# A second weight product moved to another PSUM bank pair and ahead of the gate broadcasts

## What was changed

The W2 products of a pair are issued on TensorE before the gate broadcasts, not after them, and in all four pairs they go into pB; before, the fourth pair's went into pA. A helper `ln_pump_tr` is defined and not called.

```diff
+        def ln_pump_tr():
+            if can_tr(lnp["tr"]):
+                ln_tr(*lnq[lnp["tr"]])
+                lnp["tr"] += 1
...
-                w2pair = ("B0", "B1") if ep < 3 else ("A0", "A1")
-                w2view = pB if ep < 3 else pA
                 cw10 = em("tensor", mk_w(W1, "A0", e0), waits=wfe + bw("A0"), inc="sp")
                 cw11 = em("tensor", mk_w(W1, "A1", e1), waits=wfe + bw("A1"), inc="sp")
+                cw20 = em("tensor", mk_w(W2, "B0", e0), waits=wfe + bw("B0"), inc="sp")
+                cw21 = em("tensor", mk_w(W2, "B1", e1), waits=wfe + bw("B1"), inc="sp")
                 cgb0 = em("tensor", lambda t, e=e0: t.matmul(
...
                 bank["A0"] = bank["A1"] = ("sa", cse)
-                cw20 = em("tensor", mk_w(W2, w2pair[0], e0), waits=wfe + bw(w2pair[0]),
-                          inc="sp")
-                cw21 = em("tensor", mk_w(W2, w2pair[1], e1), waits=wfe + bw(w2pair[1]),
-                          inc="sp")
-                cu = em("vector", lambda v, e0=e0, w2view=w2view: v.tensor_tensor(
-                    HP[:, e0:e0 + 2, :], s1e[:, :, :], w2view[:, :, :], op=ALU.mult),
+                cu = em("vector", lambda v, e0=e0: v.tensor_tensor(
+                    HP[:, e0:e0 + 2, :], s1e[:, :, :], pB[:, :, :], op=ALU.mult),
                     waits=[("sa", cse), ("sp", cw20), ("sp", cw21)] +
                           ([state["hp_free"]] if ep == 0 else []), inc="sv")
-                bank[w2pair[0]] = bank[w2pair[1]] = ("sv", cu)
+                bank["B0"] = bank["B1"] = ("sv", cu)
```

## The program it belongs to

```python
out_shared = silu(xf @ ws1) * (xf @ ws2) @ ws3
probs = softmax(xf @ wr);  topk_w, topk_i = top_k(probs, 6)      # gate weights, normalised
h = silu(einsum('nc,eci->nei', xf, w1)) * einsum('nc,eci->nei', xf, w2)
out_routed = einsum('nei,eic,ne->nc', h, w3, w_full)             # w_full: gate weight of each expert
x = x + attention(xn) + out_shared + out_routed                  # xf = xn = layernorm(x)
```

## Where the time went without the edit

| what | value |
|---|---|
| time, median of 2 runs | 993.37 us (992.06 to 994.68) |
| the profiled execution: its time, and the span of its slowest core | 992.66 us, 991.1 us |
| spans of the 8 cores | 975.1 to 991.1 us |
| mean granted TensorE clock, median of each die | 0.880, 0.877 |
| TensorE matmul busy | 733.2 us, 74% |
| VectorE busy | 264.7 us, 27% |
| ScalarE busy | 285.8 us, 29% |
| chain that ended last, by engine | PE 54%, DMA 16%, ACT 12%, DVE 8%, issue 8% |

### Its profile

How to read it: one execution, slowest core, us unless ns; L and a number is a source line. 1 busy time by engine, 2 the same in 40 slices (tenths; PEclk the granted TensorE clock), 3 DMA queues, 4 the chain that set the end, 5 groups by cost and what they waited for, 6 DMA issues and landing times.

```text
span 991.1 us, 12014 instructions; the slowest of 8 cores (975.1 to 991.1 us)
## 1 busy us (share of the span) xinstructions
PE 733.2 (74%) x4126; PEld 336.4 (34%) x4192; DVE 264.7 (27%) x564; ACT 285.8 (29%) x476; POOL 96.1 (10%) x133
## 2 busy tenths in 40 slices
PE   1175646664999679787865978878999769589884
PEld 1122332343444234333322334334443324234331
DVE  2314332332220341153043024223310431330120
ACT  0133223220111361362243255332112441321211
POOL 4101121201001001100200200000011001001102
PEclk9996658765999898989988987977999889899998
DMA  5915656683005401710730630000025204403407
GB/s 97 166 35 85 86 76 74 73 120 64 1 1 117 116 22 26 188 43 1 170 84 1 124 110 22 1 2 1 1 37 122 96 1 88 126 0 70 101 5 165
DMA packets 48842, 67.40 MB, mean 68 GB/s; under 512 B 20880, under 2 KB 22928, under 8 KB 48784
## 3 DMA queue, kind: packets, MB, share of 16 engines
q0 software_dynamic: 34960, 33.06, 24.3%
q1 hardware_dynamic: 13824, 33.56, 10.2%
HBM read 66.11 MB, written 16.78 MB: 84 GB/s over the span
## 4 chain that ended last, share of the span: by engine, by line
PE 54%; DMA 16%; ACT 12%; DVE 8%; issue 8%; POOL 1%; DVEq 0%; ACTq 0%; SPq 0%; POOLq 0%
PE pA L776 12%; PE pK L842 6%; PE pQ L842 6%; DMA WinNat<-x 6%; PE pB L776 5%; PE pA L427 4%; DMA XF<-x 4%; PE pA L721 3%; PE pA L443 3%; PE pB L721 3%; DVE st_s L315 3%; PE ptT L211 2%; DMA WinNat<-w_in 2%; DMA out<-WinNat 2%; DVE HP L801 2%
## 5 line engine op out<-in xcount | busy, mean ns | idle before, releaser
L776 PE MATMUL pA<-XN,W 128*128 128x512 bf16 x621 | 168.0, 427 | 82.7 <-ACT s1e L793 64.9
L776 PEld LDWEIGHTS pA<-XN,W 128*128 128x128 bf16 x640 | 67.0, 108 | 174.5 <-issue 121.2
L865 POOL DMA_DIRECT2D osb<-x x32 | 27.2, 850 | 631.3 <-ACT osb L860 624.3
L776 PE MATMUL pB<-XN,W 128*128 128x512 bf16 x377 | 86.2, 380 | 0.7 <-issue 0.3
L211 PE MATMUL ptT<-ident,WinNat 128*128 128x128 bf16 x256 | 30.1, 301 | 65.7 <-DMA WinNat<-w_in 28.2
L743 DVE TENSOR_TENSOR HS<-HS,pB 128x512 bf16<-128x512 bf16 x16 | 10.5, 685 | 195.0 <-ACT HS L735 184.7
L842 PE MATMUL pQ<-W,HP 128*128 128x512 bf16 x252 | 61.4, 384 | 0.2
L842 PE MATMUL pK<-W,HP 128*128 128x512 bf16 x253 | 60.3, 379 | 0.3
L793 ACT ACTIVATE s1e<-pA 128x1024 bf16<-128x1024 f32 x32 | 32.8, 1025 | 87.7 <-PE pA L776 87.5
L776 PEld LDWEIGHTS pB<-XN,W 128*128 128x128 bf16 x384 | 35.6, 98 | 49.9 <-issue 10.2
L317 ACT ACTIVATE xn_tm<-XF 128x1024 bf16<-128x1024 f32 x32 | 33.7, 1053 | 59.4 <-DMA XF<-x 45.1
(11 more groups left out here) (139 smaller groups left out, 945.1 us busy)
## 6 DMA issues: line engine op xcount, KB each, us to landing
XF<-x SPq DMA_DIRECT2D x32, 512.0 KB, 4.5
osb<-x POOLq DMA_DIRECT2D x32, 256.0 KB, 4.5
out<-osb SPq DMA_DIRECT2D x32, 256.0 KB, 4.9
WinNat<-x POOLq DMA_DIRECT2D x32, 256.0 KB, 5.5
out<-WinNat SPq DMA_DIRECT2D x32, 256.0 KB, 3.0
WinNat<-w_in POOLq DMA_DIRECT2D x24, 256.0 KB, 5.6
W<-w POOLq DMA_DIRECT2D x16, 256.0 KB, 7.3
W<-w POOLq DMA_DIRECT2D x1, 2048.0 KB, 20.8
```

The lines of the kernel that those rows point to most:

```text
L776: ins = t.matmul(bview[bn], Wx[:, e, ci, :], XN[:, rb, ci, :], start=(ci == 0), stop=(ci == CI - 1))
L865: em("gpsimd", lambda g, seg=seg, r=r, q=q, Hh=Hh, dst=dst: g.dma_start(out=dst, in_=xv[seg, r, q][:, 512 * Hh:512 * (Hh + 1)], accum_op=A ...
```

## A guess before measuring

It took TensorE to be bounded by waits where the change acts, 64.9 us for the Silu. Late groups 17 us, early groups 4 us and earlier multiplies 1 to 2 us: about 22 us off 993.4, 971.5 us, range 963 to 984.

## Timing with the edit

New time over old: 0.9824, so faster.

The changed kernel takes 978.0 us (median of 11 runs) beside 994.82 us of the kernel before (10 runs). One of the 11 runs, 1013.84 us, fell into a slow state in which four cores show a clock of 0.81, and the comparison leaves it out. The means of the others are 977.5 and 995.0 us, a ratio of 0.9824 with a 95% interval of 0.9796 to 0.9853. The changed kernel is faster by 1.8%, some 17.5 us, and not certainly by 2%.

What follows compares the result with a forecast made beforehand.

Steps and rivals of the forecast that it cites:

- The cause: Fourth pair's W2 on TensorE: a late Silu freeing pA delays 16 matmuls; TensorE loses 64.9 us waiting for Silu.
- All of it lies on the path: After the fourth pair: the tail, its stores, next loads and layer norms follow from the gain, about 22 us in sum.
- A smaller term: Chains ending in a layer norm: broadcasts behind W2 let the multiply start 0.45 us earlier, 1 to 2 us.
- Late groups: Four groups with late Silu: next pA matmul 5.6 us earlier, about 4.3 us staying after a colder clock, 17 us.
- Early groups: Four groups with Silu on time: 0.79 us stall goes, broadcasts move, router exposed; 0.8 to 1.3 us each, 4 us.
- The way to the other side: All eight groups pay exposed multiply and router (2.2 us) and colder clock (1.2 us): about 1010 us; over 2% slower 0.03.

Runs made afterwards that it cites:

- the 8-row filler: The changed kernel with the fourth pair's second gate broadcast repeated, 5 times in early-Silu groups and 16 in late ones: 976.08 us, ratio 0.9812.

## Review

### Why the prediction was right in kind and too large by a quarter

The forecast was 971.5 us, a gain of 22 us, with a range of 963 to 984 us; the kernel took 978.0 us, a gain of 17.5 us. The range held and the direction was right. The chance of more than 2% faster was put a little above that of less than 2%; it came out at 1.8%.

**The cause was named rightly.** In the kernel before, the fourth pair's W2 products wait for a Silu that frees pA, and in four of the eight groups (the late groups) that Silu is late behind a layer norm step on ScalarE. With the bank alone changed the kernel took 981.65 us (ratio 0.9843), with the order alone 993.33 us (0.9983, whose interval holds 1): the main cause of the gain is W2's move to pB, which lets 16 matmuls run while the Silu is late. TensorE's wait for the Silu fell from 64.9 to 37.4 us.

**All of it lies on the path: right.** The stretches around the fourth pair, added up, fell by 16.5 us, and the mean span of the cores fell by 17.6 us. A smaller term, 1 to 2 us from multiplies that start earlier in the other pairs, is not shown. The stretches from first to fourth pair did fall, from 245.3 to 243.1 us, but in the same order with the router in pA, or with the 8-row filler, they took 245.0 and 245.2 us, and order alone gave nothing that its interval can tell.

**Late groups: 4.3 us each, 17 us in all, forecast; 15.6 us measured.** The forecast let the next group's shared products start 5.6 us earlier; it was 5.1 us as the mean of the cores, since the group that was read had a slower W2 run than most. It took 1.25 us off for a lower clock behind the wait that stays; it was 1.75 us (shared products 8.8 us, before 7.1). So 3.4 us stayed in each of three groups. The fourth, which hands over to the next segment, kept 5.5 us.

**Early groups (the other four): 4 us in all forecast; 1.0 us measured. This is the step that failed.** The text said that a stall of 0.79 us goes, that the gate broadcasts (0.45 us) move into the wait for the multiply, and that the router (0.94 us) is no longer hidden, which leaves 0.8 to 1.3 us each. These terms come to 0.3 us, so the range does not follow from them. They leave out that the shared products' own wait for the multiply, 1.0 us, goes too. Added up over the four groups, what follows the fourth pair did start 4.2 us earlier: 0.7 us in each of the two groups r = 0, 1.4 us in group r = 2 of segment 1, and 1.4 us in the last group. That this is the forecast's 4 us is in part luck.

What failed is that the step counted a lower clock for late groups only. In the groups r = 0, a new wait of 1.05 us and the router's 128 x 8 products were followed by the lower clock in two or three of the eight cores, where the shared products took 8.8 us rather than 7.1; the mean lost 0.5 us, and 0.15 us each stayed. Group r = 2 of segment 1 was taken for one like them, but its router waits for the layer norm's output (3.56 us before, 2.93 us after). Its shared products were slow already and became slower, 8.6 to 9.2 us, so that 0.85 us stayed. The last group of all did no better: its tail (the products with W3) began 1.4 us earlier and ended 0.2 us later. In the slowest core this tail begins like this (timeline, changed kernel):

```profile
946.13 1.01 PE L843 MATMUL pQ<-Ws,HS 128*128 128x512 bf16 x2 [2.51 <-DVE HP L811]
946.94 2.88 PE L843 MATMUL pQ<-W,HP 128*128 128x512 bf16 x8
949.66 0.59 PE L843 MATMUL pK<-Ws,HS 128*128 128x512 bf16 x2
950.09 1.89 PE L843 MATMUL pK<-W,HP 128*128 128x512 bf16 x8
```

The first ten products of the tail take some 3.7 us behind a wait of 2.51 us, the next ten 2.3 us. As the mean of the cores the first ten took 3.6 us, and 2.8 us before the change. That is half of the 1.6 us lost in this tail. Most of the rest are waits between its later products (1.1 us, before 0.5), which differ from core to core (0 to 2.9 us); their cause was not tested.

**The way to the other side was real, in part.** The text named a way to end slower: the multiply and the router exposed in all eight groups, 2.2 us, and a colder clock, 1.2 us. (Its 1010 us is a slip: eight times 3.4 us on 993.4 us makes 1020.6 us.) This did not turn the result, but it took a part of the gain. With the router written to pA, so that it waits for the Silu and no longer for the multiply, the changed kernel took 967.66 us (0.9722). With the router left where it is and useless full-size matmuls put into its wait, which keep the clock full and shorten no wait, it took 966.08 us (0.9709). Either cure is worth some 10 to 11 us of the changed kernel's time. The two overlap, and they were not run together: how much of it is waiting and how much is clock is told only for the parts. In the three late groups that hand over within a segment, the changed kernel's shared products end 20.8 us after the fourth pair's first W1 product. The router's move gives 18.7 us (1.5 us less wait and 0.6 us of clock), the filler 19.2 us (1.8 us of clock, less 0.2 us of delay).

The Trainium skill (TensorE: Matmul & The Clock Gate, HAM oscillation) tells of a kernel whose waits let TensorE's clock fall, so that every tile starts slow. This trace agrees: 16 shared products took 5.55 us behind a wait of 3.54 us, and 15 took 3.40 us where full-size work filled such a wait. A wait alone does not tell it all here: with 8-row products in it TensorE was busy for 3.61 of 3.91 us, and 15 shared products behind it still took 5.08 us.

### What to carry to other kernels

When a product is moved into another product's wait, look at who uses its new bank next. Here the router inherited a wait for the multiply, and moving the router to a bank that is free sooner gained a further 10 us, beside 17.5 us of the whole change. And price what runs behind a wait at the clock that the trace shows after such a wait, short ones too: a wait that is only shortened or moved can still cost the same slow start.

### What the runs showed of the hardware that was not expected

Adding 15 matmuls whose result is thrown away to a late group, and 4 to an early one, made the kernel faster by about 11 us, since TensorE's granted clock behind them stayed at 1.00 (15 shared products in 3.40 us). With the same wait filled by 16 products of 8 rows, TensorE was busy for 3.61 of 3.91 us, and the clock fell to 0.65 behind it (15 in 5.08 us). The fillers differ in their rows (8 and 128), in their data and a little in the idle time that they leave (0.10 us with full-size products, 0.30 us with 8 rows), so which of these matters was not told apart. The fall also comes late: in this last case the clock was still granted in full all through the wait, and was low in the work that followed.
